# A graph layer on eight cores: the adjacency blocks of a core's own columns loaded first, and its work shared out anew between the engines

**Profiler page.** The page is one execution under the profiler, slowest core; times in us unless marked ns, Lnnn a source line. Parts: engine busy times, 40 slices in busy tenths (PEclk is TensorE's granted clock), DMA queues, the critical chain, the costliest instruction groups (busy, mean ns, idle before and its releaser), DMA issues.

```text
span 112.1 us, 1204 instructions; the slowest of 8 cores (109.0 to 112.1 us)
## 1 busy us (share of the span) xinstructions
PE 72.0 (64%) x348; PEld 58.3 (52%) x348; DVE 72.0 (64%) x132; ACT 54.4 (49%) x135; POOL 64.7 (58%) x71
## 2 busy tenths in 40 slices
PE   0003381399882692592699677879999999998000
PEld 0001270298661681481387556647678888897000
DVE  0014644848835665598797979789788842079980
ACT  4002056255650492805462543725766432688980
POOL 7000535918765457580988797977999940007770
PEclk9999999999999589959656999999999999999755
DMA  2979999999999999933998659999810000000045
GB/s 60 257 190 295 309 334 274 355 337 238 277 288 304 322 303 318 330 125 91 303 415 259 250 136 308 304 280 273 316 53 0 0 0 0 0 6 0 0 187 187
DMA packets 6054, 23.21 MB, mean 207 GB/s; under 512 B 672, under 2 KB 1312, under 8 KB 4896
## 3 DMA queue, kind: packets, MB, share of 16 engines
q1 hardware_dynamic: 6048, 23.14, 66.6%
HBM read 22.09 MB, written 1.05 MB: 206 GB/s over the span
## 4 chain that ended last, share of the span: by engine, by line
POOL 29%; PE 14%; issue 8%; DVE 8%; ACT 1%; POOLq 1%; DVEq 0%
POOL V L310 13%; PE psum L587 13%; POOL d L258 8%; POOL V L304 4%; DVE stats L524 2%; POOL diag_degree L272 2%; DVE far_sum L521 2%; POOL rstd L318 2%; DVE mean_var L528 1%; ACT far_sum L397 1%; PE psum L626 1%; POOLq L78 1%; PE psum L580 1%; DVE xl L429 1%; DVE S_lo L423 1%
## 5 line engine op out<-in xcount | busy, mean ns | idle before, releaser
L587 PE MATMUL psum<-S_hi,xh 128*128 128x512 f32 (+1 forms) x80 | 32.4, 405 | 7.8 <-DVE xl L429 7.4
L587 PE MATMUL psum<-S_lo,xh 128*128 128x512 f32 (+1 forms) x80 | 30.0, 376 | 0.0
L587 PE MATMUL psum<-S_hi,xl 128*128 128x512 f32 (+1 forms) x80 | 29.9, 374 | 0.0
L258 POOL TENSOR_TENSOR d<-degree,mhalf 128x1 f32<-128x1 f32 x16 | 16.1, 1003 | 20.5 <-DVE degree L474 9.5
L429 DVE SCALAR_TENSOR_TENSOR xl<-X,d,xh 128x512 fp32r<-128x512 f32 x16 | 21.9, 1366 | 6.0 <-ACT xh L336 6.0
L587 PEld LDWEIGHTS psum<-S_hi,xh 128*128 128x128 f32 x80 | 16.8, 211 | 11.3 <-DVE xl L429 9.2
L336 ACT ACTIVATE xh<-X,d 128x512 fp32r<-128x512 f32 x16 | 11.5, 721 | 17.0 <-issue 13.3
L557 PE MATMUL psum<-ident,far_sum 128*128 128x128 f32 x48 | 10.5, 379 | 11.5 <-DVE far_sum L451 11.5
L587 PEld LDWEIGHTS psum<-S_hi,xl 128*128 128x128 f32 x80 | 16.5, 207 | 2.5
L587 PEld LDWEIGHTS psum<-S_lo,xh 128*128 128x128 f32 x80 | 16.7, 209 | 1.9
L310 POOL TENSOR_TENSOR V<-V,shells 128x1280 f32<-128x1280 f32 (+9 forms) x10 | 17.5, 1752 | 0.0
(11 more groups left out here) (44 smaller groups left out, 82.8 us busy)
## 6 DMA issues: line engine op xcount, KB each, us to landing
shells<-in_adj SPq DMA_DIRECT2D x5, 1536.0 KB, 12.1
X<-in_x SPq DMA_DIRECT2D x16, 256.0 KB, 9.5
shells<-in_adj SPq DMA_DIRECT2D x1, 1408.0 KB, 18.0
shells<-in_adj SPq DMA_DIRECT2D x1, 1280.0 KB, 13.8
shells<-in_adj SPq DMA_DIRECT2D x1, 1152.0 KB, 7.1
shells<-in_adj SPq DMA_DIRECT2D x2, 512.0 KB, 7.5
shells<-in_adj SPq DMA_DIRECT2D x1, 1024.0 KB, 9.5
shells<-in_adj SPq DMA_DIRECT2D x1, 896.0 KB, 5.3
```

The costliest lines, as they stand in the source:

```text
L258: pool.tensor_tensor(d[:, k:k + 1], degree[:, k:k + 1], mhalf[:, 0:1], ALU.pow).then_inc(d_ready, 1)
L587: last = pe.matmul(Y[u], xs[:, m % XRING, b * F:(b + 1) * F], S[:, m, t0 * P:t1 * P], start=(m == 0 and i == 0), stop=(m == T - 1 and i == 2))
```

**Old kernel.**

- time, median of 3: 113.26 us (113.23 to 113.87)
- profiled execution, slowest core, span: 112.1 us
- spans of the 8 cores: 109.0 to 112.1 us
- mean granted TensorE clock of the cores: 0.908 to 0.959
- TensorE matmul busy: 72.0 us (64%)
- VectorE busy: 72.0 us (64%)
- ScalarE busy: 54.4 us (49%)
- GpSimd busy: 64.7 us (58%)
- DMA moved: 23.21 MB, mean 207 GB/s

**Reference program.**

```python
def reference(x, adj, L0_gnn_W):            # x 8 x 2048 x 128, adj 2048 x 2048, W 128 x 128, float32
    HW = jnp.einsum('bnf,fo->bno', H, W)    # H is x
    A_norm = jax.nn.relu((A + A.T) * 0.5)   # A is adj
    D = jnp.sum(A_norm, axis=1)
    D_safe = jnp.where(D > 0, D, 1.0)
    d_inv_sqrt = jnp.where(D > 0, D_safe ** (-0.5), 0.0)
    DAD = d_inv_sqrt[:, None] * A_norm * d_inv_sqrt[None, :]
    L_norm = jnp.eye(N, dtype=H.dtype) - DAD
    out = jnp.einsum('nm,bmo->bno', L_norm, HW)
    return jax.nn.relu(out)                 # the caller: _layernorm(x + this, axis=-1)
```

**Change tried.** Loads: the tiles are laid out in blocks. First come, for each row tile m, the four tiles of the own columns and the four transposed ones (8 tiles, "near"), and one block of the 16 own tiles, which TensorE transposes; then x of the own rows; then blocks 4 to 15 for the degrees ("far"), each with its x behind it. The ring has 128 tiles, and the buffer far_sum is gone. Each block is contiguous in memory.

Work: each near block is added and split as it comes. The own degrees are column sums of S_hi and S_lo, made by TensorE with a matrix of ones into one PSUM bank; VectorE picks the diagonal. V moves from GpSimd to VectorE, which applies the ReLU in the same instruction, so that it waits for no ScalarE; GpSimd keeps the power -0.5. The column sums of V get fixed places between the units of products (COLUMN_AT). The last three rows, where it was two, are multiplied unit by unit, unit 0 among them. ScalarE normalises two units, where it was three, and the first of them ahead of the fourth copy of Y.

```diff
+RING_TILES = 128
...
+LATE = 8
+LAST = 3
+OWN_AT = 2
+COLUMN_AT = {5: (3, 0), 6: (4, 0), 7: (5, 2), 8: (6, 2), 9: (8, 0), 10: (9, 2), 11: (10, 2), 12: (11, 0),
+             13: (11, 3), 14: (12, 0), 15: (12, 3)}
+def row_order(T, OWN):
+    far = list(range(OWN, T))
+    return far[:OWN_AT] + list(range(OWN)) + far[OWN_AT:]
+def load_blocks(T, OWN):
+    blocks = []
+    for m in row_order(T, OWN):
+        if m >= OWN:
+            blocks.append(("near", m, [(m, j, False) for j in range(OWN)] + [(j, m, True) for j in range(OWN)]))
+        elif m == 0:
+            blocks.append(("own", 0, [(i, j, False) for i in range(OWN) for j in range(OWN)]))
+    for k in range(OWN, T):
+        blocks.append(("far", k, [(k, j, False) for j in range(k, T)] + [(j, k, True) for j in range(k, T)]))
+    return blocks
...
+        ACT_UNITS = [0, 1]
+        yT = X[:, OWN:OWN + NB].rearrange("p t b f -> p t (b f)")
+        res = X[:, OWN + NB:OWN + 2 * NB]
...
+        own_T = bank[4:8]
+        own_col = bank[3]
...
+            def wait_for_room(i):
+                if frees[i] is None:
+                    return
+                kind, m, _ = blocks[frees[i]]
+                if kind == "near":
+                    sp.wait_ge(lo_done, made[m])
+                elif kind == "own":
+                    sp.wait_ge(summed, made[OWN - 1])
+                else:
+                    sp.wait_ge(v_ready, m - OWN + 1)
+                    sp.wait_ge(relu_done, m - OWN + 1)
...
+            for i, (kind, m, tiles) in enumerate(blocks):
+                if kind == "far" and m == OWN:
+                    for t in range(OWN):
+                        sp.dma_start(X[:, t], x[t]).then_inc(x_in[t], 16)
+                wait_for_room(i)
+                n = len(tiles) * P
+                sp.dma_start(ring[:, places[i] * P:places[i] * P + n],
+                             adj[at:at + P * n].rearrange("(p c) -> p c", c=n)).then_inc(block_in[i], 16)
+                at += P * n
+                if kind == "far":
+                    sp.dma_start(X[:, m], x[m]).then_inc(x_in[m], 16)
...
+            for k in range(T):
...
+            for m in order:
+                act.wait_ge(summed, made[m])
+                if m < OWN:
+                    act.activation(S_hi[:, m], row_sum(m), ACT.Relu).then_inc(hi_done, 1)
+                    act.activation(diag_relu[:, m], own_sum[:, m, cols(m)], ACT.Relu).then_inc(diag_relu_done, 1)
...
+                    act.activation(S_hi[:, m], row_sum(m), ACT.Relu, accum_out=row_near[:, m:m + 1])\
+                       .then_inc(hi_done, 1)
+            for m in range(OWN):
+                x_hi(m)
+                act.wait_ge(diag_ready, m + 1)
+                act.copy(S_hi[:, m, cols(m)], diag[:, m]).then_inc(diag_hi_done, 1)
+            for k in range(OWN, T):
+                act.wait_ge(row_added, k - OWN + 1)
+                act.activation(far_row_T(k), far_row(k), ACT.Relu, accum_out=row_far[:, k:k + 1])\
+                   .then_inc(relu_done, 1)
+                x_hi(k)
...
+            y_copied(0)
+            y_copied(1)
+            z_relu(0)
+            y_copied(2)
+            z_relu(1)
+            normalized(0)
+            y_copied(3)
+            z_relu(2)
+            y_copied(4)
+            z_relu(3)
+            z_relu(4)
+            normalized(1)
...
+            def near_sum(m):
+                if m < OWN:
+                    arrived(dve, "own", 0)
+                    dve.wait_ge(own_T_ready, m + 1)
+                    dve.tensor_tensor(own_sum[:, m], place("own", 0, m * OWN, OWN), own_T[m], ALU.add)\
+                       .then_inc(summed, 1)
+                else:
+                    arrived(dve, "near", m)
+                    dve.tensor_tensor(near_row(m), near_row(m), place("near", m, OWN, OWN), ALU.add)\
+                       .then_inc(summed, 1)
+            def row_lo(m):
+                dve.wait_ge(summed, made[m])
+                dve.wait_ge(hi_done, made[m])
+                dve.scalar_tensor_tensor(out=S_lo[:, m], in0=row_sum(m), scalar=0.0, in1=S_hi32[:, m],
+                                         op0=ALU.max, op1=ALU.subtract).then_inc(lo_done, 1)
+            def own_degree(k):
+                dve.wait_ge(own_col_ready, 1)
+                dve.scalar_tensor_tensor(out=picked[:, k], in0=own_col[:, cols(k)], scalar=TINY, in1=ident[:, :],
+                                         op0=ALU.add, op1=ALU.mult, accum_out=degree[:, k:k + 1])\
+                   .then_inc(degree_ready, 1)
+            def own_diagonal(k):
+                dve.wait_ge(degree_ready, k + 1)
+                dve.wait_ge(diag_relu_done, k + 1)
+                dve.scalar_tensor_tensor(out=diag[:, k], in0=ident_neg[:, :], scalar=degree[:, k:k + 1],
+                                         in1=diag_relu[:, k], op0=ALU.mult, op1=ALU.add).then_inc(diag_ready, 1)
...
+            def far_sum(k):
+                arrived(dve, "far", k)
+                dve.tensor_tensor(far_row(k), far_row(k), far_row_T(k), ALU.add).then_inc(row_added, 1)
+            def v_next(k):
+                dve.wait_ge(row_added, k - OWN + 1)
+                if k > OWN:
+                    dve.wait_ge(v_ready, k - OWN)
+                c = cols(k + 1 - V0)
+                dve.scalar_tensor_tensor(out=V[:, c], in0=far_row(k, k + 1, 1), scalar=0.0, in1=V[:, c],
+                                         op0=ALU.max, op1=ALU.add).then_inc(v_next_ready, 1)
+            def v_beyond(k):
+                c = slice((k + 2 - V0) * P, (T - V0) * P)
+                dve.scalar_tensor_tensor(out=V[:, c], in0=far_row(k, k + 2), scalar=0.0, in1=V[:, c],
+                                         op0=ALU.max, op1=ALU.add).then_inc(v_ready, 1)
...
+            for p, m in enumerate(order):
+                near_sum(m)
+                if p:
+                    row_lo(order[p - 1])
+            row_lo(order[-1])
+            for k in range(OWN):
+                own_degree(k)
+                own_diagonal(k)
+            for k in range(OWN):
+                x_lo(k)
+                diag_lo(k)
+            for k in range(OWN, T):
+                far_sum(k)
+                if k > LATE:
+                    x_lo(k - 1)
+                if k < T - 1:
+                    v_next(k)
+                if k < T - 2:
+                    v_beyond(k)
+                far_degree(k)
+                if k < LATE:
+                    x_lo(k)
...
+            def own_transposes():
+                arrived(pe, "own", 0)
+                for m in range(OWN):
+                    for j in range(OWN):
+                        last = pe.transpose(own_T[m][:, cols(j)], place("own", 0, j * OWN + m, 1), ident[:, :])
+                    last.then_inc(own_T_ready, 1)
+            def own_column_sums(m):
+                pe.wait_ge(hi_done, made[m])
+                pe.matmul(own_col, ones_r[:, :], S_hi[:, m], start=(made[m] == 1), stop=False)
+                pe.wait_ge(lo_done, made[m])
+                return pe.matmul(own_col, ones_r[:, :], S_lo[:, m], start=False, stop=(made[m] == T))
...
+            pe.wait_ge(consts, N_CONSTS)
+            pe.wait_ge(ones_ready, 1)
+            for p, m in enumerate(order):
+                if p == OWN_AT - 1:
+                    own_transposes()
+                last = own_column_sums(m)
+            last.then_inc(own_col_ready, 1)
+            for m in range(T - LAST):
                 for u in range(len(units)):
+                    for k in range(V0, T):
+                        if COLUMN_AT[k] == (m, u):
+                            column_sums(k)
+                    if u == 0:
+                        wait_for_operands(m)
+                    if m == 0 and u == NB - 1:
+                        pe.wait_ge(degree_ready, OWN)
...
+            for u, (b, t0, t1) in enumerate(units):
+                for m in range(T - LAST, T):
+                    if u == 0:
+                        wait_for_operands(m)
```

More of the change, by code:

```diff
@@ L30 @@
 EPS = 1e-5
-RING_TILES = 88
-TRING = 3
+RING_TILES = 128
 XRING = 6
[L35 to L52, removed]
+LATE = 8
[16 more added lines that the diff above has]
+    return blocks
 def ring_places(sizes, room):
@@ L68, in gnn_resnorm @@
 def gnn_resnorm(nc, x, adj, W, out):
-    _, T, NB, F = x.shape
+    T, _, NB, F = x.shape
     OWN = out.shape[2]
     NOWN = OWN * P
[L72 to L76, removed]
+    assert F == P and NOWN == 512 and NB == 4 and OWN == 4
+    blocks = load_blocks(T, OWN)
+    places, frees = ring_places([len(tiles) for _, _, tiles in blocks], RING_TILES)
+    block_of = {(kind, m): i for i, (kind, m, _) in enumerate(blocks)}
+    order = row_order(T, OWN)
+    made = {m: p + 1 for p, m in enumerate(order)}
     with ExitStack() as ctx:
@@ L83, in sem @@
             return ctx.enter_context(nc.semaphore(name))
-        shells = sb("shells", [P, RING_TILES * P])
+        ring = sb("ring", [P, RING_TILES * P])
         own_sum = sb("own_sum", [P, OWN, NOWN])
```

(157 more changed lines are left out.)

126 lines of the change are left out of this document (5 added, 121 removed).

**After the run.** Run time went up by 1.4%.

The changed kernel takes 115.56 us (median of 20 runs, 113.80 to 117.75); the kernel before, run beside it, 113.53 us (112.16 to 114.45). The ratio is 1.014, with a 95% interval of 1.0104 to 1.0177: slower by 1.4%, or 1.6 us, where 101.5 us was forecast. The medians take in every execution, while the ratios leave out those in which the cores of one die, or of both, ran slower, so the two differ a little.

What follows compares the result with a forecast made beforehand. Slow loads and the GpSimd row chain were taken as the bounds before. Loads to 75 us plus 4 us of row work, with stalls, put unit 0 at 81 us; the lengthened tail ends at 100.5, time 101.5 us, range 96 to 107.

Steps and rivals of the forecast that it cites:

- The change removes the chain that paces the rows: Row loop: without GpSimd's 2.60 us V addition and the slow xl, row 15 finishes some 4 us after the last block.
- Loads and first product: Loading: 22.09 MB at 303 GB/s, last block near 75 us; first product near 33 us, after 7.3 MB.
- TensorE's time and clock: Products through unit 0: 75 us at full clock; with stalls and some lower clock, unit 0 at 81 us.
- The tail, forecast 2 to 3 us longer: After unit 0: the earlier 17 us plus 2 to 3 us for normalisation on VectorE and ScalarE, ending at 100.5 us.
- The rival that was named: TensorE's products start 33 us in, at 0.67 4.3 us a row, end near 115 us; slower by over 1%: 0.03.
- The time above the span: Whole kernel: the time lies 1 us above the span, 101.5 us for an end at 100.5 us.

**Why the prediction was wrong.**

**The main cause.** The change moved V into VectorE's in-order queue, behind xl, and took out of the row loop what had filled the wait there. VectorE now stands still 12 times for xh, 16.1 us in all against 6.0 us before, and the additions to V, the next column sum and the next degree queue behind each wait. The same instructions with both additions to V ahead of xl, and xl of rows 4 to 7 behind the next row's sum, took 109.82 us (ratio to the kernel before 0.966, where the changed kernel has 1.014), and the wait for xh fell to 5.9 us. The second of these two reorderings alone took 113.25 us, so 2.2 of the 5.4 us go with it, and the other 3.2 came with the place of V on top of it. With two column sums also taken out from behind products that need the previous row's xl, it was 107.46 us. This order of work is where some 8 of the 14 us between the forecast of 101.5 us and the 115.56 us measured lie.

**"The change removes the chain that paces the rows": wrong, the step that failed.** The prediction costed what was taken away (GpSimd's addition of 2.60 us, the slow xl) and then let the rows follow the loads, with the last xl 4 us after the last block. It never laid out the new chain. The loads ended near 71 us, even earlier than the 75 us forecast, but the last xl began at 88.7 us on core 5, 17 us after them. The first unit was therefore complete at 91.8 us there, where 81 us was forecast; from then to the end of the span it was 19.0 us, where 19.5 was forecast. One row is degree 0.28, GpSimd's power up to 1.33, xh 0.72, xl 0.75, V, column sum, in series, with the next row's sum and one wait of 1.25 us or more in it: 4.3 us a row over rows 4 to 15, against 3.8 us before (means of the eight cores). The kernel before had the low part of the next row (0.68 us) between that sum and xl; the change made this split in the loading stage, and the wait ahead of xl grew by about as much, from 0.65 to 1.25 us (to 1.5 us in rows 4 to 7, where xl stands straight behind its own degree). Row 4 was 7.6 us earlier than before (mean of the cores), and 5.2 us of it were lost by row 15.

**Taking V from GpSimd: right in itself.** With V put back on GpSimd and all else as changed, the kernel took 126.35 us, where the changed kernel took 115.56. An xl of 0.75 us then took 3.24 us beside GpSimd's addition of 2.95 us, and the mean xl 1393 ns instead of 749, so VectorE was as busy as with V (70.1 and 70.3 us). The move helps; its place in the queue gave the help away.

**Loads and first product: right.** On cores 5 and 6 the DMA share is 0.97 or more from 10 to 70 us with 305 to 332 GB/s, where 303 were assumed, and the first product starts at 33.9 us (core 5), where 33 were forecast.

**TensorE's time and clock: allowed for, and not the main cause.** The granted clock of 0.67 that the prediction read between 50 and 60 us of the kernel before was that of its slowest core; on four of the others it was 1.00 there. In the changed kernel, between 30 and 40 us the granted clock was 0.50 on core 6 and 0.66 on core 5 (0.50 is the level of 1.2 GHz), after the own column sums, which TensorE makes with waits between them; on core 6 the first row took 5.3 us instead of 2.9. Later TensorE waited 8.9 and 9.3 us for xl on these cores, so there was room to make this up. The reorderings of VectorE and of two column sums took 8 us off, though the clock between 30 and 40 us was still 0.50 on the slowest core (0.50 to 0.83 on all eight). What a full clock in that stretch would bring by itself was not tried.

**The tail, forecast 2 to 3 us longer: right.** From the first statistics to the end it was 16.2 us instead of 13.3. With the order of the last units put back alone (ScalarE copies and applies the ReLU unit by unit, and normalises three units at the end) the kernel took 114.20 us (ratio 1.0023) and that stretch 14.4 us: the normalisation that ScalarE does ahead of a copy and VectorE's extra unit cost 1.8 us. The other 1.1 us most likely came with multiplying three rows a unit, since the first two units' ReLUs then come 2.95 us apart instead of 2.27; it was not tried alone. The rows had won only 2.4 us (mean of the cores), so this tail, with 0.9 us more between the last xl and the first statistics, turned a small gain into a loss of 1.4%. That is the second cause, and it is additive: with the additions to V, the two column sums and the last units all reordered the kernel took 105.81 us, ratio 0.93.

**The rival that was named** (TensorE never gets its clock, stays at 0.67, and the kernel ends near 115 us) hit the time by chance. Its mechanism did not act: from 40 to 60 us the clock was 0.95 or more on all eight cores.

**The time above the span: mis-sized by 0.8 us.** The prediction put the time 1 us above the span of the slowest core; in the 20 executions of the changed kernel it was 1.8 us above it (median). What is still open is the rest of the way from 105.8 us to the 101.5 us forecast.

**What to carry to other kernels.**

When work moves to another engine, write down that engine's new queue for one turn of the loop, with every round trip to other engines in it, and count the turn; the sum of the work removed says nothing of the pace. Ahead of an instruction that waits for a round trip put everything that needs only what is already there, the producer of the next turn's trip first. Work taken out of a loop may have been the filler of a wait: look at what stood between the start of the trip and its end before moving it.

**What the runs showed of the hardware.**

A tiny instruction of GpSimd can be held up by a long one of VectorE. GpSimd's power of 128x1 takes 0.55 us alone; when VectorE's sum of two ring operands had begun first (by up to 0.17 us), it ended 0.40 to 0.43 us behind that sum, in all 385 such rows in the traces of the changed kernel and its five reorderings, eight cores each: 2.01 us beside a sum of 1.63, 1.06 us beside one of 0.82. Who begins first decides: in the 40 rows where the sum began 0.03 to 0.53 us behind the power, the power kept its 0.55 to 0.57 us, and the sum its usual length as well (1.36 us for 128x1152). The other way round, VectorE's xl, also of two operands in SBUF, took 3.24 us beside GpSimd's addition of 2.95 us. By the Trainium skill ("SBUF — State Buffer", section "Who interferes with whom"), a VectorE instruction with two SBUF inputs contends with a GpSimd instruction that reads SBUF; these traces agree that they contend, in both directions.

This makes a loop with two paces. In the kernel with xl of rows 4 to 7 behind the next row's sum, two cores on which sums had to wait for their blocks (so that the power slipped in first, on one of them in six rows) ended 5 us earlier (105.4 us) than the others (about 110 us), with the same program: being late by 0.8 us at the load was the faster way. In other executions of that kernel it was other cores. This is read from the timelines; no run forced the order of the two.
